# Two-layer post-norm block: token rows sent in turns of one and two tiles per middle tile in the shared stage

### What does this kernel compute?

```python
scores_aE = x_aD @ router_DE
topv_aK, topi_aK = jax.lax.top_k(scores_aE, TOP_K)      # TOP_K = 2, E = 8
...
routed_in_EaD = x_aD[None, :, :] * gates_Ea[:, :, None]  # gate = sigmoid(top score)
mid_EaF = jnp.einsum('ead,edf->eaf', routed_in_EaD, w_in_eDF)
sw_EaF = jnp.einsum('ead,edf->eaf', routed_in_EaD, w_swiglu_eDF)
out_EaD = jnp.einsum('eaf,efd->ead', jax.nn.silu(mid_EaF) * sw_EaF, w_out_eFD)
shared_aF = jax.nn.silu(x_aD @ w_in_shared_FD.T) * (x_aD @ w_swiglu_FD.T)
shared_out_aD = jax.lax.stop_gradient(shared_aF @ w_out_shared_DF.T)
out_aD = shared_out_aD + jnp.sum(out_EaD, axis=0)
```

### Which lines change?

In the loop over the middle tiles 8 to 29, an even i sends two token tiles and an odd i one, in place of two for each. The 28 token tiles 4 to 31 are then sent at i = 8 to 26, before at i = 8 to 21. Nothing else is changed; each `residual` still finds its block's rows made.

```diff
                 for i in range(2 * FC, NS * FC + 2):
                     if i < NS * FC:
                         mult(i)
-                    for t in range(sent_to, min(sent_to + 2, NT)):
+                    upto = min(sent_to + 2 - i % 2, NT)
+                    for t in range(sent_to, upto):
                         dispatch(t)
-                    sent_to = min(sent_to + 2, NT)
+                    sent_to = upto
                     if i % FC == 2:
                         residual(i // FC - 1)
                 for t in range(sent_to, NT):
                     dispatch(t)
                 residual(NS - 1)
```

### Where does the old version spend its time?

The page is one execution under the profiler, slowest core; times in us unless marked ns, Lnnn a source line. Parts: engine busy times, 40 slices in busy tenths (PEclk is TensorE's granted clock), DMA queues, the critical chain, the costliest instruction groups (busy, mean ns, idle before and its releaser), DMA issues. The chain is left out here.

```text
span 1359.5 us, 22512 instructions
## 1 busy us (share of the span) xinstructions
PE 1303.1 (96%) x7737; PEld 827.0 (61%) x7738; DVE 803.6 (59%) x1559; ACT 565.8 (42%) x1242; POOL 312.8 (23%) x345
## 2 busy tenths in 40 slices
PE   8999999889999999999999999899999999999997
PEld 4556666555565666666666666446665664577776
DVE  6999999965442222222222222468788764787777
ACT  5677777551111222222222222234433432567676
POOL 1133333223771000000000000443232000244444
PEclk9999999999999999999999999999999999999999
DMA  7666665757220111111111111323111000000001
GB/s 234 219 210 210 211 210 195 242 169 261 93 97 31 35 46 46 46 43 42 46 46 46 46 43 39 120 67 101 51 39 39 14 3 12 0 1 16 17 32 62
DMA packets 78341, 118.44 MB, mean 87 GB/s; under 512 B 9489, under 2 KB 63026, under 8 KB 74290
## 3 DMA queue, kind: packets, MB, share of 16 engines
q1 hardware_dynamic: 71698, 100.52, 22.5%
q0 software_dynamic: 6144, 16.79, 3.8%
q10 hardware_dynamic: 416, 0.03, 0.0%
HBM read 84.98 MB, written 32.33 MB: 86 GB/s over the span
## 5 line engine op out<-in xcount | busy, mean ns | idle before, releaser
L1884 POOL DMA_INDIRECT m_got<-outs,slot x64 | 73.1, 1142 | 550.0 <-DMA outs<-XT 447.0
L1213 DVE TENSOR_TENSOR ro_h<-ro_bB,ro_sl 128x512 f32<-128x512 f32 x71 | 49.1, 692 | 216.3 <-PE ro_bB L1162 213.8
L625 DVE TENSOR_TENSOR_SCAN a_dcy<-a_gbc,a_ident 128x2048 f32<-128x2048 f32 x31 | 137.8, 4446 | 3.9
L2360 POOL TENSOR_TENSOR q_hr<-q_hf,q_hr 128x512 fp32r<-128x512 f32 x64 | 84.4, 1330 | 225.6 <-ACT q_hr L2155 225.6
L1169 PEld LDWEIGHTS ro_bO<-Wout,ro_hT 128*128 128x128 f32 x568 | 108.1, 190 | 45.4 <-issue 34.6
L1169 PE MATMUL ro_bO<-Wout,ro_hT 128*128 x568 | 134.3, 380 | 0.9 <-DVE ro_hT L1206 0.9
L1157 PE MATMUL ro_bA<-Win,ro_xT 128*128 x284 | 134.4, 596 | 0.0
L1162 PE MATMUL ro_bB<-Wsw,ro_xT 128*128 x284 | 133.5, 593 | 0.0
L1193 ACT ACTIVATE XT<-ro_bO 128x256 f32<-128x256 f32 x71 | 27.2, 383 | 204.9 <-PE ro_bO L1169 204.9
L1206 DVE COPY ro_hT<-ro_bH 128x512 f32<-128x512 f32 x71 | 49.1, 692 | 101.9 <-PE ro_bH L1140 101.9
L1162 PEld LDWEIGHTS ro_bB<-Wsw,ro_xT 128*128 128x128 f32 x284 | 54.0, 190 | 67.8 <-issue 67.8
(11 more groups left out here) (315 smaller groups left out, 2490.4 us busy)
## 6 DMA issues: line engine op xcount, KB each, us to landing
a_gbc<-gd SPq DMA_DIRECT2D x31, 1024.0 KB, 5.1
rows<-a_zero SPq DMA_DIRECT2D x8, 1152.0 KB, 8.9
XT<-rows SPq DMA_DIRECT2D x71, 128.0 KB, 2.0
outs<-XT SPq DMA_DIRECT2D x71, 128.0 KB, 1.7
a_xt<-in_xTt SPq DMA_DIRECT2D x8, 512.0 KB, 5.7
X<-in_x SPq DMA_DIRECT2D x8, 512.0 KB, 4.1
Win<-in_w_in SPq DMA_DIRECT2D x8, 512.0 KB, 10.5
Wsw<-in_w_sw SPq DMA_DIRECT2D x8, 512.0 KB, 10.4
```

The lines of the kernel that those rows point to most:

```text
L625: v.tensor_tensor_scan(dcy[:, :], gbc[j % 2][:, :], ident16[:, :], 0.0, ALU.mult, ALU.add).then_inc(d_done, 1)
L1884: pool.indirect_dma_start(out=got[q % 2][k][:, t, :], out_offset=None, in_=mem["outs"], in_offset=bass.IndirectOffsetOnAxis(ap=slot[:, k, ...
L2360: pool.tensor_tensor(hr[:, 1, f, :], hf[f % 2][:, :], hr[:, 0, f, :], ALU.subtract).then_inc(hl_done, 1)
```

### What were the times without the change?

| | |
|---|---|
| median of three runs | 1358.93 us |
| profiled execution: its time, its span | 1361.35 us, 1359.5 us |
| granted TensorE clock, mean | 0.993 |
| busy: PE, DVE, ACT, POOL | 1303.1, 803.6, 565.8, 312.8 us |
| window 345 to 420 us, PE busy | 75.0 of 75.0 us |
| window 420 to 435 us, PE busy | 14.16 of 15.0 us |

### What did the forecast say?

TensorE was taken to set the pace where the change acts. Gain 0 in the loop and 0 at the handover, with later stages doing the same work, gave 1359.1 us, range 1357.7 to 1361.2 us.

### What happened to the run time?

New time over old: 1.0033, so close to no change.

| | before | changed | ratio (95% interval) |
|---|---|---|---|
| median of nine runs each | 1359.08 us | 1364.03 us | 1.0033 (1.0023 to 1.0044) |
| range of the runs | 1358.07 to 1361.37 us | 1362.4 to 1365.89 us | |
| profiled execution: time, span, mean granted clock | 1361.35 us, 1359.5 us, 0.993 | 1361.7 us, 1359.8 us, 0.994 | |

The kernel is slower by 4.95 us by the medians, outside the range given. The profiled execution of the changed kernel is quicker than all nine that were timed, so its stages have to be compared one by one. Two things hide the loss in its span. Its shared stage happened to start 2 us early. And in the memory stage the trace of before holds a fall of the clock that the changed kernel's doesn't: behind the same wait of 1.27 us the same eight matmuls take 5.13 us before (granted clock 0.50 from 882 to 885 us) and 3.67 us in the changed kernel (1.00 throughout).

The account below looks back on a forecast made before the run.

Parts of the forecast that it names:

- Nothing to gain in the loop: Loop over the middle tiles: TensorE's own work fills 20.67 us per four tiles, so VectorE's added slack gains 0.
- The last rows land about 434.4 us, the first loads about 436.8 us, ahead of the first transpose at 438.70 us: Stage end: from tile 26's mult at 429.46 us, scalings, copies, issue and 2.4 us landing, then 2.4 us for the loads.
- Some 1.9 us of slack is left, and the sum is 0: Handover to the expert stage: first loads land about 1.9 us before its first transpose, so the later last tile costs 0.
- The rival named in the prediction: Stage end: last transfers and loads take nearer 5.9 us, expert stage about 3 us late, 1361.9 us; chance of over 0.2% slower 0.07.

### Why was the prediction wrong?

The change sends token rows more thinly beside the shared expert, and the prediction was no difference, 1359.1 us in a range from 1357.7 to 1361.2 us. It measured 1364.03 us against 1359.08 us, ratio 1.0033.

**Main cause.** The last of the 32 token tiles is now sent behind VectorE's product for middle tile 26, the last but one of the stage, instead of 21. GpSimd, which issues the row transfers, waits for the last one to land and then drains for 5.29 us at the end of the stage, and the barrier to the expert stage waits for that. The drain ran from 414.4 to 419.7 us, unseen, and now runs from 433.5 to 438.8 us, past the end of VectorE's work at 436.4 us. TensorE waits 3.72 us in place of 1.34 us for its first transpose of the expert stage. In each of the four traces with the last tile at 26 the barrier opens for TensorE about 0.2 us behind the drain's end. With the last tile sent one middle tile earlier and all else of the spread kept, the kernel took 1359.29 us, ratio 0.9998 (0.9989 to 1.0007). With this one tile held back in the kernel before, and nothing spread, it took 1363.96 us, ratio 1.0039 (1.0024 to 1.0055). One token tile is necessary and enough.

**"Nothing to gain in the loop": right.** TensorE set the pace, 82.56 us for sixteen middle tiles before and after; its busy time from 345 to 420 us is 75.00 of 75.00 us in both. The spread changed only how long VectorE and GpSimd stood idle.

**"The last rows land about 434.4 us, the first loads about 436.8 us, ahead of the first transpose at 438.70 us": right in outcome, the wrong thing to follow.** The rows landed about 433.4 us in a stage that ran 2 us early, about 1 us later by VectorE's products than the sum had it: GpSimd began to issue only 0.8 us after the last index copy, and 0.3 us passed between its two issues (429.62, 0.96 us long, then 430.88). The loads went at 433.43 us and still landed ahead of the transpose. When the first loads were made to read other data and go at 419.80 us, without waiting for any row, the kernel still took 1363.63 us, ratio 1.0029 (1.0018 to 1.0040). The loads were never the limit.

**"Some 1.9 us of slack is left, and the sum is 0": the failed step.** The sum followed the rows along the data path, from landing to load to first use, and stopped there. It had no term for GpSimd's own way to the barrier: landing, then 5.29 us of drain. With it the sum is 434.4 + 5.3 = 439.7 us against VectorE's arrival at 438.4 us, a delay of 1.3 us; with the landing about 1 us later, as the trace has it, the delay is about 2.3 us, and 2.4 us was measured. The drain was there to be read in the trace of before, in the rows of the barrier's line, over some 19 us ahead of the barrier.

**The second term, the clock, had no place in the sum either.** The longer wait costs more than its own length. In the changed kernel's trace the granted clock stands at 0.50 from 440 to 442 us, the lower of the two levels (1.2 and 2.4 GHz), where it was 1.00 before; eight matmuls take 3.36 us in place of 1.89 us, and 1.67 us is lost up to the second up projection of the expert stage (the first ro_bB group). The Trainium skill, TensorE: Matmul & The Clock Gate, section "Why this matters for your kernels", warns of gaps in TensorE's work because they drop the clock to the lower level; the trace agrees, with a wait of 3.72 us ahead of the fall and none after a wait of 1.34 us. The length of the last wait doesn't decide alone: in the memory stage the trace of before has such a fall beside a wait of 1.27 us, and the changed kernel's trace has none behind the same wait. With 3.0 us of useless matmuls in the gap the barrier came just as late, the clock stayed at 1.00, and the kernel took 1362.09 us, ratio 1.0021 (1.0012 to 1.0029); its eleven runs lie from 1360.66 to 1363.09 us, the nine of the changed kernel from 1362.4 to 1365.89 us. So of the handover's 4.05 us in the changed kernel's trace 2.38 us is waiting and 1.67 us clock. The clock's part varies: with the one late tile alone it is 14.13 - 8.98 - 2.37 = 2.78 us (from the start of the last down projection to the same ro_bB group, less before, less the added wait), and there the clock fell while TensorE still waited (0.81 from 437 to 438 us, 0.50 from 438 us, first transpose at 438.77 us). The mean granted clock of whole runs points the same way (0.989 to 0.994 for the changed kernel, 0.993 or 0.994 with the gap filled) but proves little: it also counts falls in other stages, and the profiled execution of before, without a fall at the handover, has 0.993 where the changed kernel's has 0.994.

**What the 4.95 us between the medians holds.** The two traces give 4.05 us at the handover, and traces with the same wait but a longer stretch at the half clock give 5.1 us (14.13 - 8.98 with the one late tile, 14.04 - 8.98 with the loads set free); the medians lie in between. That the changed kernel's slower runs are those with the longer stretch is possible, but not shown run by run; the fall in the memory stage, worth some 1.5 us, stands in three of the six traces, with and without the late tile, and adds a scatter of its own.

**The rival named in the prediction**, slow last transfers that make the expert stage start 3 us late, was right in its direction and 2.1 us short (1361.9 us), by the wrong mechanism: the transfers land in the same 2.4 us median and 5.9 us at most as before, and loads set free from them gained nothing. Where it comes near, it is luck.

What stays open is why the drain takes 5.29 us, and whether it would overlap with the transfers if GpSimd didn't wait for their landing first. Neither was tried.

### What carries over to other kernels?

When work is moved later in a stage, follow not only its data to the next user but also the engine that issues it to the end of the block: its wait, its drain and the barrier. Read the drains of the barrier's line in the trace before costing such a move; here, by an estimate from the traces, the last indirect DMA had to start some 8 us ahead of the barrier to be free (landing 2.4 us after its start, then 5.3 us of drain). A TensorE wait that grew by 2.4 us cost 4 to 5 us here, because the clock fell with it: check the granted clock in the wait and in the microseconds behind it.

### What did the runs show of the hardware?

GpSimd's drain at the end of the shared stage took 5293 ns in all six traces, begun 0.1 to 0.2 us after the branch that follows its last wait, whether its last transfers had been issued in a dense row or after 22.04 us of idle time; it does not shrink when there were only two recent transfers. In the trace of before the drain of the memory stage, which gathers by 64 indirect DMAs from GpSimd, took 7.7 us, and the ones of three blocks in which GpSimd issues none (attention, experts, MLP) 34 to 46 ns:

```profile
L165 POOLq DRAIN  x1: 46/46/46, 281.4 to 281.4; - x1
```

```profile
L1093 POOLq DRAIN  x1: 34/34/34, 439.3 to 439.3; - x1
```

```profile
L1320 POOLq DRAIN  x1: 7712/7712/7712, 1033.3 to 1033.3; - x1
```

That the long drains belong to the indirect DMAs is what these rows suggest; no run took the DMAs away. The profile shows a row transfer on GpSimd as 0.96 us, while its data landed 2.4 us after the start. The Trainium skill, Perfetto Trace Analysis, section "DMA Instruction — SWDGE (GPSIMD)", says that such an instruction ends in the profile once the descriptors are made, not once the data has moved; the two numbers here agree with that.
